# Front stage: turn of the spread weights moved behind keys and values, three token buffers, another order of the transfers

### Which function is being tuned?

```python
x = x + L0_attn(layernorm(x))          # 16 sequences x 512 tokens x 128 channels
x = x + L0_ffn(layernorm(x))
...                                    # layer 1: gated delta attention, attention and experts

def L0_attn(h):                        # 8 heads of 16, chunks
    q, k, v = h @ Wq.T, h @ Wk.T, h @ Wv.T
    o = chunked_linear_attn(q, k, v)   # causal, state carried from chunk to chunk
    o = rmsnorm(o / max(abs(sum(q * cumsum(k))), 1), norm_w)
    return o @ Wo.T

def L0_ffn(h):
    scores = sigmoid(h @ gate_w.T)     # 16 experts in 4 groups
    cw = 2.5 * normalized(top4_of_best_2_groups(scores + gate_bias))   # tokens x 16, mostly zero
    act = silu(h @ Wg) * (h @ Wu)      # 16 experts x 64
    return sum_e(cw[e] * act[e] @ Wd[e]) + shared(h)
```

### What does the change do?

- The token buffer `xt` has three parts in place of two, and the load of sequence n + 2 is issued at the start of the iteration instead of at its end.
- The issue of the output's store stands behind that of the spread weights' read in place of ahead of it.
- TensorE turns the weights `cw` into a bank of `sc` in place of `turned`, behind the third quarter of the down projection and the last keys and values, in place of ahead of both. ScalarE's copy of them comes behind its last take of keys and values.
- The transposition of the attention's output stands behind the last quarter of the down projection in place of ahead of it.
- The product with `wo` stands in the next iteration behind `scores(0)` in place of at the end of its own.

```diff
--- before.py
+++ after.py
@@ -82,7 +82,7 @@
         wkv = sb("wkv", [P, 2 * P])
         wo = sb("wo", [P, P])
         nw = sb("nw", [P, HD])
-        xt = sb("xt", [P, 2, NC, D])
+        xt = sb("xt", [P, 3, NC, D])
         h = sb("h", [P, NC, D])
         hT = sb("hT", [P, SEQ])
         qT = sb("qT", [P, 2, SEQ])
@@ -194,7 +194,7 @@
             sp.dma_start(wkv[:, P:2 * P], wv_t).then_inc(sem("weights"), 16)
 
             def load(p, n):
-                sp.dma_start(xt[:, n % 2, :, :], load_seq(x_in, 2 * p + n)).then_inc(sem(f"x_loaded{n % 2}"), 16)
+                sp.dma_start(xt[:, n % 3, :, :], load_seq(x_in, 2 * p + n)).then_inc(sem(f"x_loaded{n % 3}"), 16)
 
             load(0, 0)
             load(0, 1)
@@ -212,13 +212,13 @@
             def iteration(p, q):
                 i = 2 * p + q
                 n, k, m = q, q - 1, q - 2
+                if have(p, n) and have(p, n + 2):
+                    hold(sem("x1_ready"), i)
+                    load(p, n + 2)
                 if have(p, k):
                     hold(sem("cwT_ready"), i)
                     hold(sem(f"cw_loaded{k % 2}"), 32 * (turns(p, k) - 1))
                     sp.dma_start(cw_rows[k % 2, :, :], cwT[:, :]).then_inc(sem("cw_stored"), 16)
-                if have(p, m):
-                    hold(sem("x_used"), i - 1)
-                    sp.dma_start(load_seq(x_out, i - 2), xo[:, :, :]).then_inc(sem("stored"), 16)
                 if have(p, k):
                     hold(sem("cw_stored"), 16 * i)
                     if have(p, m - 1):
@@ -227,9 +227,9 @@
                         sp.dma_start(cws[64 * a:64 * a + 64, k % 2, :, :],
                                      cw_rows[k % 2, :, :].rearrange("(b a) t -> a b t", a=2)[a, :, :].partition_broadcast(64))\
                           .then_inc(sem(f"cw_loaded{k % 2}"), 16)
-                if have(p, n) and have(p, n + 2):
-                    hold(sem("x1_ready"), i + 1)
-                    load(p, n + 2)
+                if have(p, m):
+                    hold(sem("x_used"), i - 1)
+                    sp.dma_start(load_seq(x_out, i - 2), xo[:, :, :]).then_inc(sem("stored"), 16)
 
             steps(sp, iteration)
             sp.wait_ge(sem("stored"), 16 * NSEQ)
@@ -347,11 +347,11 @@
                 take_kv(0)
                 take_kv(1)
                 take_kv(2)
+                take_kv(3)
                 if have(p, k):
                     act.wait_ge(sem("cw_turned"), i)
                     wait(act, sem("cw_stored"), 16 * (i - 1))
-                    act.activation(cwT[:, :], turned[0:E, :], ACT.Copy).then_inc(sem("cwT_ready"), 1)
-                take_kv(3)
+                    act.activation(cwT[:, :], sc[0:E, 2, :], ACT.Copy).then_inc(sem("cwT_ready"), 1)
                 if have(p, n):
                     act.wait_ge(sem("o_turned"), i + 1)
                     act.activation(oT[:, :], turned[:, :], ACT.Copy).then_inc(sem("oT_ready"), 1)
@@ -393,6 +393,7 @@
                     if c == 0:
                         hold(sem("qkT_ready"), i + 1)
                         hold(sem("o_used"), i)
+                        hold(sem("cwT_ready"), i - 1)
                     else:
                         hold(sem("probs"), NC * i + c)
                         hold(sem("state_ready"), CARRIED * i + c)
@@ -461,6 +462,12 @@
                         last.then_inc(sem("y_sum"), 1)
 
                 scores(0)
+                if past:
+                    hold(sem("oT_ready"), i)
+                    for c in range(NC):
+                        last = pe.matmul(turned[:, c * P:(c + 1) * P], oT[:, c * P:(c + 1) * P], wo[:, :],
+                                         start=True, stop=True)
+                    last.then_inc(sem("mixed"), 1)
                 expert(0)
                 attend(0)
                 expert(1)
@@ -507,32 +514,25 @@
                 keys_values(1)
                 down(1)
                 keys_values(2)
+                down(2)
+                keys_values(3)
                 if past:
+                    hold(sem("o_used"), i + 1 if now else i)
                     hold(sem("cw_ready"), i)
+                    for c in range(NC):
+                        last = pe.transpose(sc[0:E, 2, c * P:(c + 1) * P], cw[:, c, :], ident[:, :])
+                    last.then_inc(sem("cw_turned"), 1)
+                down(3)
+                if now:
+                    hold(sem("on_ready"), i + 1)
                     if then:
                         hold(sem("hT_ready"), i + 2)
-                    for c in range(NC):
-                        last = pe.transpose(turned[0:E, c * P:(c + 1) * P], cw[:, c, :], ident[:, :])
-                    last.then_inc(sem("cw_turned"), 1)
-                down(2)
-                keys_values(3)
-                if now:
-                    hold(sem("on_ready"), i + 1)
-                    if past:
-                        hold(sem("cwT_ready"), i)
-                    elif then:
-                        hold(sem("hT_ready"), i + 2)
+                    elif past:
+                        hold(sem("ex_ready"), i)
                     for c in range(NC):
                         last = pe.transpose(turned[:, c * P:(c + 1) * P],
                                             on[:, c * H:(c + 1) * H, :].rearrange("p h e -> p (h e)"), ident[:, :])
                     last.then_inc(sem("o_turned"), 1)
-                down(3)
-                if now:
-                    hold(sem("oT_ready"), i + 1)
-                    for c in range(NC):
-                        last = pe.matmul(turned[:, c * P:(c + 1) * P], oT[:, c * P:(c + 1) * P], wo[:, :],
-                                         start=True, stop=True)
-                    last.then_inc(sem("mixed"), 1)
 
             steps(pe, iteration)
 
@@ -659,8 +659,8 @@
                 pair(2)
                 take(1)
                 if then:
-                    dve.wait_ge(sem(f"x_loaded{(n + 1) % 2}"), 16 * turns(p, n + 1))
-                    sums(xt[:, (n + 1) % 2, :, :], st, mv, ve, sem("var_ready"))
+                    dve.wait_ge(sem(f"x_loaded{(n + 1) % 3}"), 16 * ((n + 1) // 3 + 1))
+                    sums(xt[:, (n + 1) % 3, :, :], st, mv, ve, sem("var_ready"))
                 pair(3)
                 mask(2)
                 if past:
@@ -669,7 +669,7 @@
                 take(2)
                 if then:
                     dve.wait_ge(sem("rstd_ready"), i + 2)
-                    scaled(h, xt[:, (n + 1) % 2, :, :], mv, rstd).then_inc(sem("h_ready"), 1)
+                    scaled(h, xt[:, (n + 1) % 3, :, :], mv, rstd).then_inc(sem("h_ready"), 1)
                 pair(5)
                 mask(3)
                 if past:
@@ -711,7 +711,7 @@
                        .then_inc(sem("x_used"), 1)
                 if now:
                     dve.wait_ge(sem("mixed"), i + 1)
-                    dve.tensor_tensor(x1[:, :, :], xt[:, n % 2, :, :], turned[:, :].rearrange("p (c d) -> p c d", c=NC), ALU.add)\
+                    dve.tensor_tensor(x1[:, :, :], xt[:, n % 3, :, :], turned[:, :].rearrange("p (c d) -> p c d", c=NC), ALU.add)\
                        .then_inc(sem("x1_ready"), 1)
                 made[part] += links[0]
```

### What did one profiled run look like?

How to read it: one execution, slowest core, us unless ns; L and a number is a source line. 1 busy time by engine, 2 the same in 40 slices (tenths; PEclk the granted TensorE clock), 3 DMA queues, 4 the chain that set the end, 5 groups by cost and what they waited for, 6 DMA issues and landing times. The chain is left out here.

```text
span 4153.9 us, 156173 instructions
## 1 busy us (share of the span) xinstructions
PE 3444.7 (83%) x66741; PEld 2420.7 (58%) x66741; DVE 2957.8 (71%) x5649; ACT 1928.1 (46%) x3735; POOL 1728.7 (42%) x2578
## 2 busy tenths in 40 slices
PE   5888888864599999999999999999999985888860
PEld 3555555534366666676676667766766664555530
DVE  4777666635677787787787777777887652788749
ACT  1322222214455555555555555555555432677640
POOL 1333333321255655555656555655555551000001
PEclk8999999985799999999999999999999996999965
DMA  0222222229322222222222222222222221011115
GB/s 28 50 52 52 52 52 52 50 56 106 81 52 51 54 56 47 51 54 56 52 52 56 53 49 52 54 52 55 53 54 54 44 39 57 22 31 26 26 27 154
DMA packets 687681, 219.62 MB, mean 53 GB/s; under 512 B 529744, under 2 KB 660760, under 8 KB 686616
## 3 DMA queue, kind: packets, MB, share of 16 engines
q1 hardware_dynamic: 687000, 209.64, 25.7%
HBM read 155.16 MB, written 54.29 MB: 50 GB/s over the span
## 5 line engine op out<-in xcount | busy, mean ns | idle before, releaser
L1592 PE MATMUL d_pa<-d_wv,d_hs 128*128 128x512 f32 x1024 | 521.6, 645 | 5.2 <-issue 2.8
L1821 DVE SCALAR_TENSOR_TENSOR d_acc<-d_pa,d_cq,d_acc 128x512 f32<-128x512 f32 x576 | 431.2, 749 | 48.4 <-ACT d_acc L1407 32.8
L1384 POOL TENSOR_TENSOR d_prod<-d_ablk,d_tblk 128x15 f32<-128x15 f32 (+7 forms) x960 | 346.0, 360 | 220.7 <-DMA d_ablk<-a_blocks 148.0
L1388 POOL TENSOR_TENSOR d_tblk<-d_tblk,d_prod 128x28 f32<-128x28 f32 (+7 forms) x896 | 350.3, 391 | 70.2
L1374 POOL TENSOR_TENSOR d_f<-d_ms,d_mhalf 128x16 f32<-128x16 f32 x64 | 240.1, 3752 | 328.5 <-DVE d_ms L1875 328.5
L1369 POOL TENSOR_TENSOR d_dd<-d_dd,d_allowed 128x1024 f32<-128x1024 f32 x64 | 151.2, 2363 | 357.9 <-DVE d_dd L1854 357.9
L1592 PEld LDWEIGHTS d_pa<-d_wv,d_hs 128*128 128x128 f32 x1024 | 190.9, 201 | 186.6 <-issue 177.1
L1407 ACT ACTIVATE d_acc<-d_pa,d_cq 128x512 f32<-128x512 f32 x192 | 131.9, 687 | 330.6 <-PE d_pa L1567 328.5
L266 POOL TENSOR_TENSOR a_act<-a_act,a_cws 128x512 f32<-128x512 f32 x128 | 160.4, 1266 | 275.5 <-DMA a_cws<-cw_rows 159.3
L1567 PE MATMUL d_pa<-d_hq,d_wqk 128*128 128x259 f32 x768 | 224.8, 416 | 56.2 <-DVE d_acc L1821 29.9
L1821 DVE SCALAR_TENSOR_TENSOR d_acc<-d_pc,d_cq,d_acc 128x512 f32<-128x512 f32 x192 | 144.1, 751 | 100.2 <-ACT d_acc L1407 95.6
(11 more groups left out here) (385 smaller groups left out, 8606.7 us busy)
## 6 DMA issues: line engine op xcount, KB each, us to landing
a_cws<-cw_rows SPq DMA_DIRECT2D x32, 1024.0 KB, 10.2
d_dd<-running SPq DMA_DIRECT2D x128, 256.0 KB, 4.3
d_hs<-h_t SPq DMA_DIRECT2D x512, 32.0 KB, 2.5
t_blocks<-d_tblk SPq DMA_DIRECT2D x128, 128.0 KB, 1.7
a_blocks<-d_at SPq DMA_DIRECT2D x512, 16.0 KB, 1.8
d_ablk<-a_blocks SPq DMA_DIRECT2D x64, 128.0 KB
d_tt<-t_blocks SPq DMA_DIRECT2D x512, 16.0 KB
d_ti<-t_blocks SPq DMA_DIRECT2D x384, 16.0 KB, 1.9
```

The costliest lines, as they stand in the source:

```text
L1384: link(pool.tensor_tensor(prod[:, 0:n, 0:s + 1], ablk[:, s, s + 1:SB].unsqueeze(2).to_broadcast([P, n, s + 1]), tblk[:, 0, s, 0:s + 1].uns ...
L1388: link(pool.tensor_tensor(tblk[:, 0, s + 1:SB, 0:s + 1], tblk[:, 0, s + 1:SB, 0:s + 1], prod[:, 0:n, 0:s + 1], ALU.subtract))
L1592: last = pe.matmul(pa[:, B + m, :], hs[:, u % 2, t, :], wv[:, t, cols(m)], start=(t == 0), stop=(t == TAPS - 1))
L1821: last = dve.scalar_tensor_tensor(out=own, in0=raw(p, u, e)[:, :, t:t + QT], scalar=cq[:, t, col:col + 1], in1=own, op0=ALU.mult, op1=ALU.add)
```

### How fast was the old version?

| what | value |
|---|---|
| time, median of 3 runs | 4158.87 us (4154.79 to 4166.24) |
| profiled execution, its time | 4156.53 us |
| its span in the trace | 4153.9 us |
| mean granted TensorE clock | 0.916 |
| TensorE busy | 3444.7 us (83%) |
| VectorE busy | 2957.8 us (71%) |
| ScalarE busy | 1928.1 us (46%) |
| GpSimd busy | 1728.7 us (42%) |
| one front iteration, from the first mask to the next (423.76 to 476.14 us) | 52.4 us |

### Faster or slower?

The edit saved 2.6% of the run time.

The changed kernel takes 4052.48 us (median of 4 runs, 4046.88 to 4060.7) against 4157.41 us before (median of 4). The ratio is 0.9744, 95% interval 0.9725 to 0.9763: 105 us, or 2.6%, off. The forecast was 4080 us (4055 to 4112), so the direction is right and the size too small: 105 us in place of 79.

The account below looks back on a forecast made before the run. In the front iteration of about 52 us, whichever of TensorE and VectorE is late sets the pace. 48 + 31 = 79 us off 4158.9 gives about 4080 us, 4055 to 4112 in 8 of 10 cases.

Parts of the forecast that it names:

- The turn behind the last keys and values: End of a front iteration: third quarter and keys_values(3) run inside TensorE's wait for `cw`, 3.4 us about 14 times, 48 us.
- The share of the clock: Behind TensorE's stall for `cw` the clock had dropped: the quarter there took 3.56 us against 2.17 us ahead.
- The tokens: VectorE's wait for the next tokens, 2.9 us in 13 iterations, should go with three buffers: up to 37 us, counted about 31.
- the discount: TensorE was held by the tokens' wait, but not for all of it: about 31 us counted of up to 37.
- The spread weights: Their transfer, for which GpSimd waits 118.8 us in 13 times, should start some microseconds earlier; given nothing.
- The way to end slower: scores(0) waits for ScalarE's copy, TensorE's clock drops over the hand-over: about 1.5 us more per iteration, 4180 us; slower: 0.02.

### Why was the prediction right in direction and too small in size?

**The main cause, outright.** Of the 96 us between the two profiled executions, 92.9 lie in the front stage (the medians differ by 105 us). They come from two shortened stretches in each of its iterations, told here by VectorE's four masks (its product of each chunk's attention scores with the causal mask) and by its last operation on `cw`, the weights of each token for each expert; all are means of 12 iterations. (1) From `cw` to the next iteration's first mask an iteration needed 9.76 us and needs 5.97: TensorE does the third quarter of the down projection and the last keys and values while it would have waited, and its clock no longer falls to half. (2) From the second to the third mask it needed 9.69 and needs 6.93 us: VectorE's wait for the tokens is gone. The second part pays only because the spread weights also arrive earlier: with the third token buffer alone the kernel took 4135.72 us against 4144.44 us, ratio 0.9986 (0.996 to 1.0011). The step of the forecast that failed in kind is the one that gave this earlier arrival nothing. With only the output's store put back ahead of the spread weights' read, the front stage came out 77.8 us shorter than before in place of 92.9. That is close to the forecast's 79 us, but by luck: both of its terms were too small, and contention between VectorE and GpSimd, which it left out, took back about as much (1.1 us an iteration).

**The turn behind the last keys and values (forecast: 3.4 us, 14 times, 48 us).** Right in mechanism, too small in size. The term was taken from an iteration in which the slowed quarter took 3.56 us; in the iteration before it the same quarter took 4.04 us, the keys and values 1.06 in place of 0.60 us. The stretch mostly alternates between two lengths, near 9.2 and 10.4 us (8.97 to 10.51), its mean is 9.76, and the saving is 3.79 us. With TensorE's and ScalarE's new order alone the kernel took 4070.09 us against 4144.44 us, and the front stage was over 74.4 us earlier: 12 times 3.79 are 45.5 us, 12 times 1.42 us come from the tokens' stretch (9.69 to 8.27), because the transfers are issued earlier against the masks, and about 12 us from the first and last iterations. The forecast did not count the second of these at all, and of the third it counted two more iterations of the turn, 7 us.

**The share of the clock.** The forecast said that the clock had dropped behind the stall, and this holds: with four unread products in the stall and no other change, the granted clock behind it was 1.00 in place of 0.50 to 0.57, the stretch fell to 7.64 us, and the kernel took 4116.74 us against 4144.44 us. So 2.12 of the 3.79 us are clock, and 1.67 are work done inside the wait. In the forecast's sum the clock's part was 3.56 - 2.17 = 1.39 us, since it took the slowing of the third quarter only. But everything behind the stall was slowed until the clock came back, the turn of `cw` too (0.89 and 1.01 us in place of 0.60) and in about every other iteration the keys and values (1.06 in place of 0.60) and the turn of the attention's output (0.85 in place of 0.60). The work done inside the wait was 2.04 us in the forecast (2.17 + 0.60 - 0.73), a little too large.

**The tokens (forecast: up to 37 us, counted as 31).** The number that came out is near the upper bound, 2.76 us an iteration in 12 or 13 of them, 33 to 36 us; the discount, for TensorE not following VectorE entirely, was wrong. In the whole change TensorE follows at once: nothing of the 2.76 us comes back between the third mask and `cw` (7.72 before against 7.73 us from the third to the fourth mask, 19.32 against 19.28 us from there to `cw`). The wait itself was 3.0 us; 0.3 us of it comes back as contention, since an addition of VectorE that follows the tokens (128x4) takes 841 in place of 513 ns; it took 171 ns with the third buffer alone, where it lay ahead of the multiplications. But the step behind the term was wrong in kind: the wait was priced as if it could be taken away by itself. By itself it brought 10.2 us in the trace and nothing that the timing can tell from zero.

**The spread weights ("TensorE hardly waits for GpSimd, so I give this nothing").** This is the step that failed most. It is true that no engine waits for GpSimd's multiplications by the spread weights: from 100 to 850 us no row of waits shows it. The cost comes another way: while GpSimd multiplies (1.26 us each), some of VectorE's small operations on SBUF stand until the multiplication is over. With the third buffer alone two of them, with two inputs in SBUF, took 1034 and 1019 ns in place of 192 and 184, and the stretch from the third to the fourth mask grew by 2.1 us. With two of GpSimd's multiplications cut to 8 columns on top of that they took 233 and 221 ns, the stretch was 7.56 us, and the kernel took 4095.34 us against 4133.73 us. Neither VectorE's reciprocal (553 ns in every kernel) nor its mask, which reads PSUM (1.2 us), is stretched. The Trainium skill ("SBUF — State Buffer", section "Who interferes with whom") says that a VectorE instruction with two SBUF inputs contends with a GpSimd instruction that reads SBUF, and that the loser is blocked for the whole instruction and not slowed; these rows agree. They also show operations with one SBUF tensor as input caught in the same way: the addition of 1 to the 128x64 exponentials took 731 ns in the kernel before, 750 ns in the changed one, and 184 ns where it fell between two multiplications. So the change did not remove the contention, it kept it from growing. What is left can be estimated from the durations in the changed kernel: that addition, the 128x64 sum behind it (643 ns against 224) and one of the four scalings of the tokens (1.38 against 0.34 us) lose some 2 us in each iteration.

**The order of the two transfers.** This is the same term from the side of SyncE. Before, the read of the spread weights stood behind the store of the output, which waits until VectorE has made it, 0.8 us ahead of the next mask; the read was issued 0.2 us ahead of that mask. With the store put back ahead of the read in the otherwise changed kernel the read was issued 1.6 us ahead of the mask in place of 2.5, the front stage was over 15.1 us later, and the kernel took 4071.48 us against 4144.44 us before. TensorE's new order alone took 4070.09 us, so without the order of the issues the third buffer added nothing that the timing shows (3.4 us in the trace). With TensorE's order as before, the third buffer and the order of the issues together took 4086.29 us against 4133.73 us, with the read issued 4.7 us ahead of the mask; in the trace that is 53.5 us, of which the third buffer alone brought 10.2. So the parts do not add up by themselves.

**The sum.** The forecast per iteration was 3.4 and about 2.4 us; measured were 3.79 and 2.76 us. Over 12 iterations that is 79.0 us in place of 70, and another 13.9 us lie in the first and last iterations, where the same stretches exist in part and which were not taken apart; the forecast's counts of 14 and 13 give them 9. The range ended at 4055 us and the median is 4052.48 us. The profiled pair shows 96 us and the medians 105; the changed kernel's own runs spread over 14 us, and the profiled one is the slowest, 4060.7 us.

**The way to end slower** that the forecast named, scores waiting for ScalarE's copy of the turned weights and the clock falling over the hand-over, did not happen. In the iteration shown the copy ends at 382.1 us and the scores start at 383.88 us, at a granted clock of 1.00.

**What stays open.** Why the stretch behind the stall alternates between two lengths before was not tried. Nor was the third buffer left out with the other two parts kept, so what the third buffer is worth in the final arrangement is known only in another order of adding. And the gains by part are read from one trace of each kernel; that the order of the issues pays is borne out by the times as well, its 15.1 us are not.

### What carries over to other kernels?

A wait that ends at the same time as another transfer is not removed by itself: VectorE's tokens and GpSimd's weights landed together (VectorE's wait for the first ended at 437.5 us and GpSimd's for the second at 436.9 us in one iteration before), and with the first early and the second late the gain turned into contention. When an engine is moved forward in time, look at what the GpSimd instructions then lie beside. Here VectorE's operations with two SBUF inputs, and its additions and scalings of one SBUF tensor, were stretched to the end of GpSimd's multiplication (192 to 1034 and 184 to 731 ns), while its reciprocals (553 ns) and its reads from PSUM (1.2 us) were not, and this shows as longer operations and not in any row of waits. A stall of TensorE is to be priced with the slower clock behind it, as a mean of several iterations: here the clock was more than half of it, 2.12 of 3.79 us.

### What did the runs show of the hardware that was not expected?

- VectorE's 128x32 operation with two SBUF inputs took 192 ns free and 1034 ns on average (1.3 us at most in the timeline shown) beside GpSimd's multiplication of 128x512, which itself kept its 1.26 us. A 128x64 addition with one SBUF input took 184 ns between two such multiplications and 731 ns beside one.
- Four unread products in a 4 us stall of TensorE made the kernel 28 us faster by the medians, since the granted clock behind it stayed at 1.00.
- The kernel before, unchanged, ran from 4120 to 4166 us in 19 runs on one chip: the difference of two single runs under about 20 us says little here.
